# 16-bit q, k and v under a bound computed on the chip, and the context computed turned

## The chip, the cores and the metric

The kernel runs on one core of one Trainium2 chip. The metric is the device time of one execution in microseconds (us). What is compared is this kernel before and after one change.

## The reference, cut to what matters

One transformer layer with conditioning. x has 16 sequences of 128 tokens and 256 features; there are 8 query heads and one key/value head of 32 features each, and an MLP of width 1024.

```
h = ada_rms(x, cond, ln1)            # x * rsqrt(mean(x^2) + eps), times w * (1 + cond @ tw.T) per sequence
q, k, v = h @ Wq.T, h @ Wk.T, h @ Wv.T        # 8 heads, 1 head, 1 head
q, k = rope(q), rope(k)
attn = softmax(q @ k.T / sqrt(32))            # full 128 x 128 per head and sequence
x = x + (attn @ v) @ Wo.T
h = ada_rms(x, cond, ln2)
out = x + (silu(h @ Wg.T) * (h @ Wu.T)) @ Wd.T
```

## The kernel before, in words

The result has to be close to 32-bit arithmetic, so nearly every matmul is made of three: both operands are split into a high part (fp32r) and a low part, and hi*hi, hi*lo and lo*hi are added in PSUM (`three_passes`, L622 to L624). ScalarE mostly makes the high parts (an activation with Copy), VectorE or GpSimd the low parts (a subtraction).

Every engine has its program written out by hand, with semaphores between them. A sequence is called t. Attention works on one sequence at a time, the MLP on a pair of sequences m = (2m, 2m + 1). The steps of one sequence are: `project_qkv` (TensorE), `qkv_out` (ScalarE takes v out, scaled by rstd1), `rope` (VectorE, scaled by rstd1), `rope_sum`, `qk_high` and `qk_low` (q and k split), `turn_qk` (TensorE turns them so that the 32 features lie on partitions), `k_out` and `q_out` (ScalarE copies them out of PSUM), `scores`, `row_max` (VectorE, negated maximum of each row), `exps` (ScalarE, Exp with the maximum as bias), `turn_probs` (TensorE), `p_high` and `p_low` (the turned probabilities in two fp16 parts, times 4096), `context`, then the normalisation on VectorE, `project_out`, `residual`, the second norm and the turn of x2 (`turn_x2`).

The eight heads are two halves i = 0, 1 of four heads, and each half has one PSUM bank (`half0_ps`, `half1_ps`). Scores, turned probabilities and context of a half share that bank, one after the other. Sequences 0 and 1 are handled ahead of the loop, with sequence 1 in the MLP's banks; `schedule` then runs `part` once per pair. In `part`, TensorE puts MLP pieces (six matmuls each, of the MLP of the pair before) between the steps of attention: `PIECES` (L63) lists how many stand at each of eight places. So the order on TensorE is fixed, and a step that is not ready stops everything behind it. VectorE, ScalarE and GpSimd run their own fixed orders.

The context of a half is, per head, the turned probabilities as weights (128x128) and v as the moving operand: three bf16 parts of v and a column of ones, 97 columns, once for the high and once for the low part of the probabilities. VectorE then takes the reciprocal of the sum of each head (`context_sums`, L933), adds the three parts (L934) and multiplies (`normalise`, L942); TensorE turns the result (`turn_context`, L711), since `project_out` needs features on partitions.

The first microseconds wait for transfers. TensorE runs fillers there (`first_warm`, `keep_warm`) that compute nothing of use; six of them stand between `ada_scale(0)` (the conditioning scales) and the first projection.

## Time and profile before

| | |
|---|---|
| median of 3 runs | 256.85 us (255.57 to 257.86) |
| the profiled execution: its own time | 257.69 us |
| the profiled execution: its span | 255.9 us |
| TensorE matmuls busy | 245.3 us, 96% |
| VectorE busy | 181.2 us, 71% |
| ScalarE busy | 168.8 us, 66% |
| GpSimd busy | 124.3 us, 49% |

The span runs from the first to the last instruction of the profiled execution; its own time has 1.8 us around it. PE is TensorE, PEld its weight loads, DVE VectorE, ACT ScalarE, POOL GpSimd. Busy means that an instruction is in progress: matmuls overlap their neighbours in the pipeline, so the duration of one matmul (about 0.28 us) is longer than the spacing from one start to the next (about 0.12 us), and it is the spacing that counts in a dense stretch. L12 is line 12 of the kernel.

### The profile page before, as it was taken

The page shows a single profiled execution, that of the slowest core. Times are in us where ns is not written, and L with a number is a line of the kernel's source. Part 1 is how long each engine was busy: PE and PEld are TensorE (multiplying, and loading weights), DVE is VectorE, ACT ScalarE, POOL GpSimd, SP SyncE. Part 2 cuts the span into 40 slices and gives each one's busy share as a digit, 9 for nine tenths or more (in the row PEclk, how much of TensorE's full clock was granted, in tenths as well). Part 3 has the DMA queues.
Part 4 walks back from the last instruction along what each step waited for, and adds up shares of the span by engine and source line. Part 5 has one row for each costly group of instructions (what it writes and reads, how often), then busy time and mean ns, then how long its engine had stood idle before and what let it go on. Part 6 is the DMA issues. An engine that isn't in the chain of part 4 may idle for free.

```text
span 255.9 us, 6608 instructions
## 1 busy us (share of the span) xinstructions
PE 245.3 (96%) x2071; PEld 232.6 (91%) x2071; DVE 181.2 (71%) x429; ACT 168.8 (66%) x483; POOL 124.3 (49%) x223
## 2 busy tenths in 40 slices
PE   6999788999999999999999999999999999999995
PEld 2787567999999999999999999999999999999995
DVE  5589775687778778687759778678759767575352
ACT  3789796885856776677666785687656774652230
POOL 1356977179824655165714564364715661343140
PEclk9999997999999999999999999999999999999999
DMA  6894342000010000000010001000010001000101
GB/s 187 291 406 125 113 140 85 0 3 1 3 42 0 3 1 28 12 0 0 0 41 0 0 0 41 0 0 0 0 41 0 0 0 44 1 3 0 44 0 41
DMA packets 6399, 10.84 MB, mean 42 GB/s; under 512 B 1136, under 2 KB 2032, under 8 KB 6256
## 3 DMA queue, kind: packets, MB, share of 16 engines
q1 hardware_dynamic: 5952, 10.32, 11.6%
q10 hardware_dynamic: 432, 0.34, 0.5%
q8 instruction: 8, 0.13, 0.2%
q14 instruction: 7, 0.06, 0.1%
HBM read 8.55 MB, written 2.10 MB: 42 GB/s over the span
## 4 chain that ended last, share of the span: by engine, by line
PE 86%; DVE 5%; ACT 3%; issue 3%; DMA 1%; ACTq 0%
PE mlp_ps L622 18%; PE mlp_ps L623 17%; PE mlp_ps L624 17%; PE half_ps L682 5%; PE half_ps L690 5%; PE half_ps L699 4%; PE bank_b L666 2%; PE bank_a L622 2%; PE bank_a L623 2%; PE bank_a L624 2%; PE bank_a L661 2%; PE bank_b L622 2%; DMA lnw_sb<-in_ln_w_dram 1%; PE bank_a L711 1%; PE bank_b L623 1%
## 5 line engine op out<-in xcount | busy, mean ns | idle before, releaser
L622 PE MATMUL mlp_ps<-h_hi,wgu_hi 128*128 (+1 forms) x256 | 74.7, 292 | 0.0
L623 PE MATMUL mlp_ps<-h_lo,wgu_hi 128*128 (+1 forms) x256 | 71.9, 281 | 0.0
L624 PE MATMUL mlp_ps<-h_hi,wgu_lo 128*128 (+1 forms) x256 | 71.9, 281 | 0.0
L309 POOL TENSOR_TENSOR m_lo<-wgu_sb,m_hi 128x512 fp32r<-128x512 f32 x31 | 40.0, 1290 | 43.7 <-ACT m_hi L491 43.7
L622 PEld LDWEIGHTS mlp_ps<-h_hi,wgu_hi 128*128 128x128 f32 x256 | 48.6, 190 | 0.1
L623 PEld LDWEIGHTS mlp_ps<-h_lo,wgu_hi 128*128 128x128 f32 x256 | 48.6, 190 | 0.0
L624 PEld LDWEIGHTS mlp_ps<-h_hi,wgu_lo 128*128 128x128 f32 x256 | 48.3, 189 | 0.0
L983 DVE SCALAR_TENSOR_TENSOR wgu_sb<-wgu_sb,mlp_ps 128x512 f32<-128x512 f32 x32 | 22.0, 687 | 32.9 <-ACT wgu_sb L486 32.9
L446 ACT ACTIVATE probs<-half_ps,minus_max 128x128 f32<-128x128 f32 x120 | 34.4, 379 | 13.4 <-DVE minus_max L918 13.4
L622 PE MATMUL mlp_ps<-wd_hi,m_hi 128*128 128x256 f32 x128 | 38.3, 299 | 0.0
L623 PE MATMUL mlp_ps<-wd_lo,m_hi 128*128 128x256 f32 x128 | 36.1, 282 | 0.0
L624 PE MATMUL mlp_ps<-wd_hi,m_lo 128*128 128x256 f32 x128 | 35.9, 281 | 0.0
L491 ACT ACTIVATE m_hi<-wgu_sb 128x512 fp32r<-128x512 f32 x32 | 20.3, 636 | 11.7 <-DVE wgu_sb L990 11.6
L486 ACT ACTIVATE wgu_sb<-mlp_ps 128x512 f32<-128x512 f32 x32 | 19.2, 601 | 11.6 <-PE mlp_ps L624 11.0
L303 POOL TENSOR_TENSOR var<-ms,eps 128x1 f32<-128x1 f32 x16 | 3.0, 190 | 45.4 <-ACT junk L465 45.4
L624 PEld LDWEIGHTS mlp_ps<-wd_hi,m_lo 128*128 128x128 f32 x128 | 24.2, 189 | 0.0
L623 PEld LDWEIGHTS mlp_ps<-wd_lo,m_hi 128*128 128x128 f32 x128 | 24.2, 189 | 0.0
L622 PEld LDWEIGHTS mlp_ps<-wd_hi,m_hi 128*128 128x128 f32 x128 | 24.0, 188 | 0.1
L924 DVE SCALAR_TENSOR_TENSOR pT_lo<-half_ps,pT_hi 128x512 f16<-128x512 f32 x30 | 19.3, 684 | 5.8 <-ACT pT_hi L453 5.8
L990 DVE SCALAR_TENSOR_TENSOR wgu_sb<-wgu_sb,mlp_ps 128x512 f32<-128x512 f32 x32 | 21.9, 685 | 0.9
L453 ACT ACTIVATE pT_hi<-half_ps 128x512 f16<-128x512 f32 x30 | 16.5, 601 | 9.1 <-PE half_ps L690 9.1
L918 DVE TENSOR_REDUCE minus_max<-half_ps 128x4 f32<-128x512 f32 x30 | 19.3, 683 | 0.7 <-PE half_ps L682 0.6
(143 smaller groups left out, 586.0 us busy)
## 6 DMA issues: line engine op xcount, KB each, us to landing
wgu_sb<-in_wgu_dram SPq DMA_DIRECT2D x2, 1024.0 KB, 7.3
xT_sb<-in_xT_dram SPq DMA_DIRECT2D x7, 256.0 KB, 3.0
x_sb<-in_x_dram SPq DMA_DIRECT2D x7, 256.0 KB, 3.1
out_dram<-x_sb SPq DMA_DIRECT2D x7, 256.0 KB, 2.0
wd_sb<-in_wd_dram SPq DMA_DIRECT2D x1, 1024.0 KB, 10.4
tw_sb<-in_tw_dram SPq DMA_DIRECT2D x2, 256.0 KB, 3.7
wqkv_sb<-in_wqkv_dram ACTq DMA_DIRECT2D x1, 320.0 KB, 3.4
x_sb<-in_x_dram SPq DMA_DIRECT2D x2, 128.0 KB, 3.3
```

The source lines that it names most:

```text
L309: nc.gpsimd.tensor_tensor(m_lo[:, 2 * q:2 * q + 2], act_m[q % 2], m_hi[:, 2 * q:2 * q + 2].bitcast(F32), ALU.subtract).then_inc(m_lo_done, 1)
L446: e = nc.scalar.activation(probs[:, h], head_bank(t, i)[:, (h % HH) * S:(h % HH + 1) * S], ACT.Exp, bias=minus_max[:, h:h + 1])
L453: nc.scalar.activation(pT_hi[:, HH * i:HH * i + HH], head_bank(t, i).rearrange("p (h t) -> p h t", t=S), ACT.Copy, scale=P_SCALE).then_inc ...
L486: nc.scalar.activation(th, mlp_ps[:, k:k + 2, 0], ACT.Tanh, scale=0.5).then_inc(tanh_done, 1)
L491: nc.scalar.activation(m_hi[:, 2 * q:2 * q + 2], act_m[q % 2], ACT.Copy).then_inc(m_hi_done, 1)
L622: nc.tensor.matmul(out_ap, a_hi, b_hi, start=first, stop=False)
L623: nc.tensor.matmul(out_ap, a_hi, b_lo, start=False, stop=False)
L624: return nc.tensor.matmul(out_ap, a_lo, b_hi, start=False, stop=last)
L918: nc.vector.tensor_reduce(minus_max[:, half], head_bank(t, i).rearrange("p (h t) -> p h t", t=S), AX.X, ALU.max, negate=True).then_inc(max ...
L924: nc.vector.scalar_tensor_tensor(pT_lo[:, half], head_bank(t, i).rearrange("p (h t) -> p h t", t=S), P_SCALE, pT_hi[:, half], ALU.mult, AL ...
L983: nc.vector.scalar_tensor_tensor(sg, th, 1.0, mlp_ps[:, k:k + 2, 0], ALU.add, ALU.mult).then_inc(gate_done, 1)
L990: nc.vector.scalar_tensor_tensor(act_m[q % 2], sg, 0.5, mlp_ps[:, k:k + 2, 1], ALU.mult, ALU.mult).then_inc(m_done, 1)
```

## The change

q, k and v are kept in fp16 instead of fp32r and bf16. To keep them in range, a bound on the size of q, k and v is computed first. ScalarE sums the squares of each row of the weights (`qkv_weight_norms`), VectorE multiplies them by the squared conditioning scales (`bound_terms`), TensorE adds over the partitions with a matrix of ones (`bound_sum`), VectorE takes the maximum over the sequences (`unscales`), and GpSimd raises it to the power -0.5 (`scales`) and multiplies rstd1 by it, one more operation per sequence. The scores come out scaled and are put right in `exps` (scale=unscale) and behind `row_max`, which becomes a reduction, a wait and a multiplication. v is put right when the context is normalised.

The turns of q and k are 16-bit. `k_out` becomes one operation. The scores become sixteen matmuls of 128 columns, each on one half of the rows of the array (64 partitions), instead of eight of 256 columns with a block-diagonal k.

The context is computed turned: v (32 columns: high part, low part, or ones) is the weight and the probabilities move, and the four heads of a half write to four strips of 32 output partitions. That is 48 matmuls of 128 columns per sequence, in twelve rounds of four: four rounds for the context of the first half, two and two for the sums of the two halves, four for the context of the second. The sums come out repeated over the 32 features, so the reciprocal is of 128x256, and one operation multiplies context, reciprocal and v_unscale. `turn_context` and the sums of three parts are gone, and the scores of the next sequence wait for the one product of this one (ctx_done).

On VectorE, here ahead of the loop for the second sequence of a pair, behind `gate_pair`: half0_ps and half1_ps are the banks of the two halves, rden the reciprocals, ctx_n and ctx_t the normalised context. Before:

```order
L924 SCALAR_TENSOR_TENSOR pT_lo<-half1_ps,pT_hi 128x512 [waits p_hi_done]
L933 RECIPROCAL half0_ps<-half0_ps 128x4 [waits ctx_done,ctx_mm]
L934 TENSOR_REDUCE ctx_sum<-half0_ps 128x128
L933 RECIPROCAL half1_ps<-half1_ps 128x4 [waits ctx_done,ctx_mm]
L934 TENSOR_REDUCE ctx_sum<-half1_ps 128x128
L942 TENSOR_TENSOR ctx_n<-ctx_sum,half0_ps 128x128 [waits c_turned,ctx_summed,rden_done]
L942 TENSOR_TENSOR ctx_n<-ctx_sum,half1_ps 128x128 [waits c_turned,ctx_summed,rden_done]
```

Now, with the row maxima of the next sequence behind the dots:

```order
L961 SCALAR_TENSOR_TENSOR pT_lo<-half1_ps,pT_hi 128x512 [waits p_hi_done]
L968 RECIPROCAL rden<-half1_ps 128x256 [waits ctx_done,den_mm]
L976 SCALAR_TENSOR_TENSOR ctx_t<-half0_ps,v_unscale,rden 128x256 [waits c_lo_done,rden_done,ctx_mm]
...
L953 TENSOR_REDUCE raw_max<-half0_ps 128x4 [waits exp_done,scores_mm]
L956 TENSOR_SCALAR minus_max<-raw_max,unscale 128x4 [waits raw_max_done]
L953 TENSOR_REDUCE raw_max<-half1_ps 128x4 [waits exp_done,scores_mm]
L956 TENSOR_SCALAR minus_max<-raw_max,unscale 128x4 [waits raw_max_done]
```

Six small operations between p_low and what follows became two wide ones, and each row maximum is followed by a wait and a multiplication.

On VectorE at the start of the program, between the conditioning scales (ada) and the first low part of h. Before:

```order
L1088 TENSOR_SCALAR ada<-half0_ps,lnw_sb 128x16
L1078 SCALAR_TENSOR_TENSOR wqkv_lo<-wqkv_sb,wqkv_hi 128x2x256 [waits qkv_w_hi,ld_wqkv]
L1080 TENSOR_TENSOR wqkv_lo<-wqkv_sb,wqkv_hi 128x2x64
L882 SCALAR_TENSOR_TENSOR h_lo<-xT_sb,ada,h_hi 128x128 [waits ada_done,h_hi_done]
L882 SCALAR_TENSOR_TENSOR h_lo<-xT_sb,ada,h_hi 128x128
```

Now:

```order
L1119 TENSOR_SCALAR ada<-half0_ps,lnw_sb 128x16
L1128 SCALAR_TENSOR_TENSOR w_bound<-ada,w_norm 128x16 [waits norm_done,ada_done]
L1128 SCALAR_TENSOR_TENSOR w_bound<-ada,w_norm 128x16
L1109 SCALAR_TENSOR_TENSOR wqkv_lo<-wqkv_sb,wqkv_hi 128x2x256 [waits qkv_w_hi,ld_wqkv]
L1111 TENSOR_TENSOR wqkv_lo<-wqkv_sb,wqkv_hi 128x2x64
L1134 TENSOR_REDUCE bound<-half1_ps 128x1 [waits bound_mm]
L1136 TENSOR_SCALAR unscale<-bound 128x1 [waits bound_done]
L1141 CAST ident16<-ident_sb 128x128 [waits ld_ident]
L917 SCALAR_TENSOR_TENSOR h_lo<-xT_sb,ada,h_hi 128x128 [waits ada_done,h_hi_done]
```

Five operations came in ahead of h_lo, and two of them wait, for ScalarE's norms and for TensorE's sum. On TensorE the two matmuls of `bound_sum` stand between `ada_scale(0)` and the six fillers and wait for bound_in.

The diff, cut to its core:

```diff
+BOUND_SCALE = 2 * HID * 2.0**-30
+BOUND_MIN = 1e-30
...
-        q_hl = sb("q_hl", [P, NQ, 2, HD], F32R)
-        k_hl = sb("k_hl", [P, 2, 4, HD], F32R)
-        q_st = sb("q_st", [P, NQ // 2, S], F32R)
-        k_bd = sb("k_bd", [P, 2, 2, S], F32R)
-        v_parts, v_rest = [sb("v0_parts", [P, VW], BF16), sb("v1_parts", [P, VW], BF16)], sb("v_rest", [P, HD])
+        q_hl, k_hl = sb("q_hl", [P, HH, 2, 2, HD], F16), sb("k_hl", [P, 5, HD], F16)
+        ident16 = sb("ident16", [P, P], F16)
+        q_st, k_st = sb("q_st", [P, NQ // 2, S], F16), sb("k_st", [P, 2, S], F16)
+        v_parts = [sb("v0_parts", [P, 3, HD], F16), sb("v1_parts", [P, 3, HD], F16)]
...
+        def context_of(t):
+            return head_bank(t, 0)[:, 0:C * S].rearrange("p (c t) -> p c t", c=C)
+        def sums_of(t):
+            return head_bank(t, 1)[:, 0:C * S].rearrange("p (c t) -> p c t", c=C)
...
-                nc.gpsimd.tensor_tensor(rstd1[:, s:s + 1], var1[:, s:s + 1], minus_half[:], ALU.pow).then_inc(rstd1_done, 1)
+                nc.gpsimd.tensor_tensor(raw_rstd1[:, s:s + 1], var1[:, s:s + 1], minus_half[:], ALU.pow).then_inc(var1_done, 1)
...
+                nc.gpsimd.tensor_tensor(rstd1[:, s:s + 1], raw_rstd1[:, s:s + 1], qkv_scale[:], ALU.mult).then_inc(rstd1_done, 1)
...
-                nc.gpsimd.tensor_tensor(parts[:, 0:HD], v, zeros[:], ALU.add).then_inc(v_step, 1)
-                wait(pool, v_step, 3 * t + 1)
-                nc.gpsimd.tensor_tensor(v_rest[:], v, parts[:, 0:HD], ALU.subtract).then_inc(v_step, 1)
-                wait(pool, v_step, 3 * t + 2)
-                nc.gpsimd.tensor_tensor(parts[:, HD:2 * HD], v_rest[:], zeros[:], ALU.add).then_inc(v_step, 1)
-                wait(pool, v_step, 3 * t + 3)
-                nc.gpsimd.tensor_tensor(parts[:, 2 * HD:3 * HD], v_rest[:], parts[:, HD:2 * HD],
-                                        ALU.subtract).then_inc(v_done, 1)
+                nc.gpsimd.tensor_tensor(parts[:, 0], v, zeros[:], ALU.add).then_inc(v_step, 1)
+                wait(pool, v_step, t + 1)
+                nc.gpsimd.tensor_tensor(parts[:, 1], v, parts[:, 0], ALU.subtract).then_inc(v_done, 1)
...
-                for i in range(2):
-                    rows = slice(64 * i, 64 * i + 64)
-                    k = nc.scalar.activation(k_bd[rows, :, i], qkv_bank(t)[rows, 0:2 * S].rearrange("p (l t) -> p l t", l=2), ACT.Copy)
-                k.then_inc(k_ready, 1)
+                nc.scalar.activation(k_st[:], turned16(qkv_bank(t))[:, 0:2], ACT.Copy).then_inc(k_ready, 1)
...
             def c_high(t):
-                wait(act, c_turned, t + 1)
+                wait(act, ctx_done, t + 1)
...
+            def qkv_weight_norms():
+                act.wait_ge(qkv_w_hi, 1)
+                for c in range(C):
+                    norm = nc.scalar.activation(w_junk[:], wqkv_hi[:, c].bitcast(F32), ACT.Square, accum_out=w_norm[:, c:c + 1])
...
             def scores(t):
...
-                for i in range(2):
-                    if not second(t):
-                        wait(pe, ctx_done, i + 1 if isinstance(t, int) and t == 2 else 2 * (t - 1) + i + 1)
-                    for a in range(2):
-                        for l in range(2):
-                            mm = nc.tensor.matmul(head_bank(t, i)[:, a * 2 * S:(a + 1) * 2 * S], q_st[:, 2 * i + a],
-                                                  k_bd[:, l].rearrange("p h t -> p (h t)"), start=(l == 0), stop=(l == 1))
-                    mm.then_inc(scores_mm, 1)
+                if not second(t):
+                    wait(pe, ctx_done, 1 if isinstance(t, int) and t == 2 else t)
+                for r in range(HH):
+                    for l in range(2):
+                        for i in range(2):
+                            rows = slice(64 * i, 64 * i + 64)
+                            mm = nc.tensor.matmul(head_bank(t, i)[:, r * S:(r + 1) * S], q_st[rows, r], k_st[rows, l],
+                                                  start=(l == 0), stop=(l == 1))
+                            if r == HH - 1 and l == 1:
+                                mm.then_inc(scores_mm, 1)
...
+            def context(t):
+                def terms(out_ap, i, values):
+                    n = 2 * len(values)
+                    for k in range(n):
+                        p, v = (pT_hi, pT_lo)[k % 2], v_parts[second(t)][:, values[k // 2]]
+                        for j in range(HH):
+                            mm = nc.tensor.matmul(out_ap[HD * j:HD * j + HD], v, p[:, HH * i + j], start=(k == 0), stop=(k == n - 1))
+                    return mm
+                wait(pe, v_done, t + 1)
+                wait(pe, p_lo_done, 2 * t + 1)
+                terms(context_of(t)[:, 0], 0, (0, 1))
+                wait(pe, p_lo_done, 2 * t + 2)
+                terms(sums_of(t)[:, 0], 0, (2,))
+                terms(sums_of(t)[:, 1], 1, (2,)).then_inc(den_mm, 1)
+                terms(context_of(t)[:, 1], 1, (0, 1)).then_inc(ctx_mm, 2)
...
-                    turn_context(t, mid)
...
+            def bound_sum():
+                pe.wait_ge(bound_in, 1)
+                for c in range(C):
+                    mm = nc.tensor.matmul(half_ps[1][:, 4 * C * B:4 * C * B + B], ones[:], w_bound[:, c], start=(c == 0), stop=(c == C - 1))
+                mm.then_inc(bound_mm, 1)
...
             ada_scale(0)
+            bound_sum()
             first_warm(SPARE["before_qkv"])
...
-                nc.vector.tensor_reduce(minus_max[:, half], head_bank(t, i).rearrange("p (h t) -> p h t", t=S), AX.X, ALU.max,
-                                        negate=True).then_inc(max_done, 1)
+                nc.vector.tensor_reduce(raw_max[:, half], head_bank(t, i).rearrange("p (h t) -> p h t", t=S), AX.X, ALU.max,
+                                        negate=True).then_inc(raw_max_done, 1)
+                wait(dve, raw_max_done, 2 * t + i + 1)
+                nc.vector.tensor_scalar(minus_max[:, half], raw_max[:, half], unscale[:], None, ALU.mult).then_inc(max_done, 1)
...
+            def reciprocals(t):
+                wait(dve, den_mm, t + 1)
+                wait(dve, ctx_done, t)
+                nc.vector.reciprocal(rden[:], sums_of(t)).then_inc(rden_done, 1)
+            def normalise(t):
+                wait(dve, ctx_mm, 2 * t + 2)
+                wait(dve, rden_done, t + 1)
+                wait(dve, c_lo_done, t)
...
+                nc.vector.scalar_tensor_tensor(ctx_t[:], context_of(t), v_unscale[:], rden[:], ALU.mult,
+                                               ALU.mult).then_inc(ctx_done, 1)
```

## Rows read from the trace of the kernel before

**Rows 1.** The page: busy time of each engine, and the chain by engine.

```profile
PE 245.3 (96%) x2071; PEld 232.6 (91%) x2071; DVE 181.2 (71%) x429; ACT 168.8 (66%) x483; POOL 124.3 (49%) x223
...
PE 86%; DVE 5%; ACT 3%; issue 3%; DMA 1%; ACTq 0%
```

**Rows 2.** Stretches: busy (count) PE, PEld, DVE, ACT, POOL; PEclk; DMA; GB/s.

```profile
94.80:123.10 28.30, 28.13 (x255) 27.73 (x254) 21.48 (x51) 19.75 (x58) 13.92 (x27) 1.00 0.02 9
```

**Rows 3.** The list of waits, TensorE: total us, times, longest.

```profile
PE half_ps L682 <- issue: 1.4, 7, 0.4
```

**Rows 4.** Timeline of TensorE in the loop: start, us, instruction, idle before.

```profile
97.23 0.22 PE L699 MATMUL half_ps<-v_parts,pT_hi 128*128 128x97 bf16 x1
...
97.92 0.36 PE L622 MATMUL mlp_ps<-wd_hi,m_hi 128*128 128x256 f32 x1
98.12 0.28 PE L623 MATMUL mlp_ps<-wd_lo,m_hi 128*128 128x256 f32 x1
98.24 0.28 PE L624 MATMUL mlp_ps<-wd_hi,m_lo 128*128 128x256 f32 x1
...
98.72 0.38 PE L661 MATMUL bank_a<-ident_sb,k_hl 128*128 128x128 f32 x2
...
99.29 0.36 PE L622 MATMUL mlp_ps<-wd_hi,m_hi 128*128 128x256 f32 x1
...
100.71 1.19 PE L682 MATMUL half_ps<-k_bd,q_st 128*128 128x256 f32 x8 [0.17 <-issue]
101.74 0.28 PE L622 MATMUL mlp_ps<-h_hi,wgu_hi 128*128 x1
```

**Rows 5.** Timeline of VectorE in the same stretch.

```profile
97.89 0.19 DVE L933 RECIPROCAL half_ps<-half_ps 128x4 f32<-128x4 f32 x1 [0.55 <-PE half_ps L699]
97.99 0.53 DVE L934 TENSOR_REDUCE ctx_sum<-half_ps 128x128 f32<-128x384 f32 x1
...
99.42 0.74 DVE L963 SCALAR_TENSOR_TENSOR h_lo<-mlp_ps,ada,h_hi 128x128 f32 x2
...
102.26 1.28 DVE L918 TENSOR_REDUCE minus_max<-half_ps 128x4 f32<-128x512 f32 x2
104.21 0.42 DVE L952 TENSOR_TENSOR x_sb<-x_sb,bank_b 128x256 f32 x1 [0.67 <-PE bank_b L624]
106.14 0.69 DVE L983 SCALAR_TENSOR_TENSOR wgu_sb<-wgu_sb,mlp_ps 128x512 f32<-128x512 f32 x1 [1.51 <-ACT wgu_sb L486]
```

**Rows 6.** Groups by line, VectorE: form, count; busy us, mean ns; idle before.

```profile
L918 DVE TENSOR_REDUCE minus_max<-half_ps 128x4 f32<-128x512 f32 x30 | 19.3, 683 | 0.7 <-PE half_ps L682 0.6
...
L963 DVE SCALAR_TENSOR_TENSOR h_lo<-mlp_ps,ada,h_hi 128x128 f32 x20 | 6.5, 347 | 0.4 <-issue 0.3
L947 DVE TENSOR_TENSOR cT_lo<-bank_a,cT_hi 128x256 fp32r<-128x256 f32 x14 | 5.9, 421 | 3.1 <-ACT cT_hi L459 3.1
L933 DVE RECIPROCAL half_ps<-half_ps 128x4 f32<-128x4 f32 x30 | 5.6, 187 | 5.7 <-PE half_ps L699 5.6
```

**Rows 7.** Timelines of ScalarE and TensorE in the pair.

```profile
99.22 0.77 ACT L435 ACTIVATE k_bd<-bank_a 64x256 fp32r<-64x256 f32 x2 [1.30 <-PE bank_a L661]
...
120.98 1.17 ACT L446 ACTIVATE probs<-half_ps,minus_max 128x128 f32<-128x128 f32 x4
...
122.95 1.04 PE L690 MATMUL half_ps<-ident_sb,probs 128*128 128x128 f32 x8
```

**Rows 8.** Timeline of all engines at the start.

```profile
5.16 0.29 ACT L562 ACTIVATE wqkv_hi<-wqkv_sb 128x128 fp32r<-128x128 f32 x1
...
5.54 1.89 PE L831 MATMUL half_ps<-cond_sb,tw_sb 128*128 128x16 f32 x8 [0.79 <-DMA lnw_sb<-in_ln_w_dram]
...
7.27 2.72 PE L636 MATMUL mlp_ps<-pT_hi 128*128 128x512 f16 x6
...
7.50 0.56 POOL L269 TENSOR_TENSOR rstd<-var,minus_half 128x1 f32<-128x1 f32 x1
7.53 0.38 DVE L1088 TENSOR_SCALAR ada<-half_ps,lnw_sb 128x16 f32<-128x16 f32 x2 [1.35 <-PE half_ps L831]
```

180 lines of the change are left out of this document (89 added, 91 removed).

## The prediction

> **What bounds the kernel now.** I read the page's busy shares first, then its chain. TensorE is busy 96% of a span of 255.9 us, and it carries 86% of the chain that ended last [rows 1]. The stretches come next: one turn of the loop (two sequences, called a pair here) takes 28.3 us, with TensorE busy 28.13, VectorE 21.48, ScalarE 19.75 and GpSimd 13.92 of them, at a granted clock of 1.00 [rows 2]. So in the loop TensorE sets the pace and the others have 7 to 14 us of slack per pair. The list of waits agrees: the only one of TensorE's that comes back in every pair is 1.4 us in seven pieces at the scores [rows 3]. A microsecond taken from TensorE is worth a microsecond only as long as VectorE, whose slack is smallest, does not become late at a point where TensorE waits for it. The whole prediction hangs on that.
>
> **TensorE's own work, per sequence.** Durations are start to start, as matmuls overlap [rows 4].
> - Context: sixteen matmuls of 97 columns take 97.92 - 97.23 = 0.69 us, 43 ns each, 0.44 ns a column. Now there are 48 of 128 columns, 56 ns each at that rate. If the four strips of a round run side by side it is 12 x 56 = 0.68 us; if not, 48 x 56 = 2.7 us. I take 0.90 (75 ns a round), near the lower end, because the present pair of weight load and matmul already fits in 43 ns: +0.2.
> - Turning q and k: the six 32-bit turns last from 98.72 to 99.29, 0.57, and behind such a change the second matmul comes 0.20 after the first (97.92 to 98.12) where 0.12 is usual (98.12 to 98.24), so 0.65 in all. Six 16-bit ones of 128 columns at 56 ns are 0.34, and some of the 0.08 may stay: -0.27 (bounds -0.1 and -0.31).
> - Scores: eight of 256 columns, 100.71 to 101.74, 1.03 us. Sixteen of 128 columns, in pairs on the two halves of the rows, are 0.45 if a pair overlaps and 0.90 if not. I take 0.58, nearer the first for the same reason as above: -0.45.
> - Turning the context, two 32-bit turns at 0.57/6 = 0.10 and the 0.08 behind them, 0.28, and the wait of 0.17 ahead of the scores goes over into the one below: gone, -0.28.
> - Changes between full array, row halves and column strips, four per sequence. No row shows one. The bounds are nothing and the part of a matmul's 0.28 that now hides under its neighbour, 0.16 each. I take 0.10 for all four, nearest the 0.08 that a change to turns costs.
> Sum: -0.7 us per sequence, -1.4 per pair, if TensorE alone decides.
> The Trainium skill, "TensorE: Matmul & The Clock Gate", in the part on why a gap is 56 ns, holds that start to start never drops below about 25 ns; 48 x 25 = 1.2 us in place of my 0.90, which would put the sum at 264. The smallest spacing in this trace is 43 ns, so no row decides it.
>
> **VectorE's work, per sequence.** Removed: two reciprocals, two sums, two products, from 97.89 to 99.42, 1.53 us [rows 5]. Added:
> - One reciprocal of 128x256. Before it was 128x4. The trace brackets it so: 128x512 takes 683 ns and 128x256 takes 421, so an ordinary operation is 158 ns and 1.03 ns an element [rows 6]; 256 elements would be 0.42. But the 128x4 reciprocal takes 187, 25 more than 158 + 4, or 6 ns extra an element; and the sum behind it starts 0.10 us later [rows 5], 8 ns an element over the 0.07 that lies between starts otherwise. That is 7 to 9 ns an element, 2.0 to 2.4 us. I take 2.2, since two rows point there; 0.42 stays as the other end and is a rival.
> - One scaled product of 128x256 with a pointer scalar: 347 ns for 128 such elements [rows 6], 0.13 more for 256: 0.48.
> - The row maxima: two reductions lie 0.60 apart now, 1.28 in all [rows 5]. Each is now waited for and then rescaled: 0.68 + 0.05 + about 0.17, twice, 1.8: +0.5.
> Sum: -1.53 + 2.2 + 0.05 + 0.48 + 0.5 = +1.7 us, 3.4 per pair: VectorE goes from 21.5 to about 24.9 of 28.3. It still fits; the order is what hurts.
>
> **The wait that appears.** scores(t+1) write into the banks that hold the context and its sums, so they wait for ctx_done. First sequence of a pair: context starts at 97.23. The sums are complete after 32 of 48 matmuls, 0.6, plus 0.16 for the last to land: 98.0. Reciprocal to 100.2, product to 100.75, scores at 100.8. TensorE has two MLP pieces (six matmuls at 0.12, 0.71 each) and the turns of q and k ahead of the scores: 97.23 + 0.9 + 0.1 + 0.71 + 0.42 + 0.71 = 100.07, and so idles 0.7 us. The scores start 0.1 later than the present 100.71 and gain only their own 0.45: -0.35. Behind the late product on VectorE stand the correction of h2 in two operations, the two final additions (finish), c_low and both row maxima; c_low ends near 102.5, and the projection that needs it would start at 102.8: covered by 0.3. The idle 0.67 and 1.51 us further on [rows 5] absorb most of the 1.8, but not all: the gate pair of 106.14 comes about 0.35 later, and p_low of the second sequence already stands directly behind such work. So that context doesn't start earlier, its scores come only 0.15 earlier than now, and with their own 0.45 some 0.6 has been won. The exponentials behind them end at 122.15 today; their probabilities are turned from 122.95, the second half of them from about 123.4 [rows 7]. The later product (0.3), the maxima (0.5) and the residual that ScalarE has to see between the two groups of exponentials push them back by about 1.0, to 123.2, while TensorE would now want the second half at 122.8. Net of a pair: **-0.2 us**, between -1.0 (strips at their lower end, less lateness) and +1.0 (1.2 us of context).
>
> **ScalarE, GpSimd and the queues.** k_out is one operation in place of two that take 0.77 together [rows 7]: -0.4. c_high now waits for ctx_done straight, 0.4 later in the first half, with norm1_high behind it; its reader stands in VectorE's queue behind c_low anyway. split_v loses two small operations and rstd1 gains one, on an engine that is idle for half of the pair, so less work there, not more. All of it counts nothing under TensorE's 28 us; without that cover it would be a small gain. No DMA and no SyncE instruction moves.
>
> **Before the loop.** The new bound stands on the only path there is. ada ends at 7.91 [rows 8]. The norms of the weights on ScalarE are over by then (wqkv_hi ends near 5.45, two squares with their reads 1.4). Two small products to 8.3; the two matmuls with ones are four passes of the kind of which eight take 7.27 - 5.54 = 1.73 now, 0.22 each: 9.2. TensorE waits for them with six fillers and the first projection queued behind, so all these start 1.9 us later. VectorE's reduction, scaling and the 16-bit identity put h_lo about 1.25 later, inside that. GpSimd's extra power, and the two powers behind it (0.56 each), give rstd1 at about 11.4, still ahead of the projection's end. Then three sequences pass with VectorE on the chain, +0.7 each once the dropped turn (0.6) and k_out (0.4) are taken off 1.7: +2.0. Together +3.9, between +1 and +6.
>
> **Sum.** The profiled execution took 257.69 us for its span of 255.9. Seven pairs give -1.4, the start +3.9: 260.2 against 257.69. The median shown is 0.8 lower, 256.85, which makes 259.4; I say **260**. The last sequences and the final MLP I leave as they are.
>
> **The rivals.**
> 1. The strips don't overlap. For it: no row shows any overlap of matmuls. Against it: only that the array is addressed in disjoint parts. Context 2.7 (+2.0), scores 0.90 (-0.13), other savings -0.57: +1.3 per sequence, and the reciprocal hides under it. 257.7 + 14 x 1.3 + 6.5 = 282. Decides from about 1.2 us of context on. Chance 0.10.
> 2. Each change of array layout exposes the full 0.16. Half of it falls in the idle 0.7 of the first sequence; the rest is +0.8 per pair: 266. Chance 0.08. The Trainium skill, "TensorEngine Tiling (Array Packing)", Key Properties, has it that "changing tiling mode (not just tile) drains the TensorE"; by that rule this rival is the outcome, and no row here shows such a change.
> 3. **The other side:** the reciprocal takes 1.03 ns an element, 0.42 us. Its place is VectorE between sums and product; product done 1.1 us after the sums, while TensorE has 2 us of work ahead of the scores; it turns where the reciprocal stays under 1.4 us. Then -0.73 x 14 and a start of +1.5: 249. For it: a 4-element row can be long for other reasons, as it writes to PSUM. Against it: two measures agree. Chance 0.20.
> 4. Long reciprocal, but matmul work at all lower bounds and the maxima hidden: -1.0 per pair, start +1: 252. Chance 0.14.
>
> **Numbers.** My forecast has 0.48, from 255 to 265. One per cent, 2.6 us, is about what can be told from no change; the forecast lies on that edge, so 0.28 slower and 0.20 same. Rivals 1 and 2 are slower, 0.18. Rival 3 is faster 0.18 and same 0.02; rival 4 faster 0.08, same 0.06. Faster 0.26, same 0.28, slower 0.46. The range 249 to 268 takes in the forecast, rival 2, most of 4 and about half of 3: 0.8.
>
> **What would show it.** The reciprocal's mean (2.0 to 2.4, or 0.4); the time from the first strip matmul to the next MLP matmul (0.9, or 2.7); TensorE idle ahead of the scores, released by VectorE's ctx_t, about 0.7 in first sequences; VectorE near 25 us per pair; the first projection 1.9 us later. I am wrong if the reciprocal is short, if strips queue up, or if the start absorbs the bound.

## The result, and the profile after

The changed kernel takes 264.39 us (median of 4 runs, 263.29 to 266.08) against 257.36 us (4 runs, 255.57 to 258.06) of the kernel before: ratio 1.028, 95% interval 1.024 to 1.032, slower. The forecast was 260, 3.2 us above the 256.85 shown then: slower, as it came, and the range of 249 to 268 holds the time, but the step is 7.0 us, more than twice the one forecast.

The page of the changed kernel, busy time and chain, answers to [rows 1]:

```profile
PE 239.8 (91%) x2683; PEld 218.9 (83%) x2683; DVE 196.7 (74%) x404; ACT 172.6 (65%) x471; POOL 117.7 (45%) x208
...
PE 47%; DVE 19%; ACT 12%; issue 8%; DVEq 1%; ACTq 1%
```

TensorE has 5.5 us less to do, and its share of the chain fell from 86% to 47%; VectorE's rose from 5% to 19% and ScalarE's from 3% to 12%. Stretches, with the columns of [rows 2]: five before the loop, and one pair.

```profile
30.00:35.00 5.00, 1.64 (x46) 1.23 (x38) 4.61 (x6) 1.48 (x5) 3.38 (x4) 0.94 0.53 152
35.00:40.00 5.00, 3.53 (x16) 2.70 (x16) 2.29 (x8) 3.51 (x11) 1.64 (x5) 0.50 0.47 159
40.00:45.00 5.00, 3.64 (x31) 2.62 (x30) 3.91 (x10) 3.92 (x13) 3.29 (x4) 0.87 0.02 8
45.00:50.00 5.00, 3.33 (x62) 2.75 (x63) 3.59 (x6) 3.67 (x11) 4.30 (x9) 0.81 0.00 0
...
92.00:120.20 28.20, 27.09 (x344) 25.66 (x336) 22.83 (x46) 20.05 (x57) 12.98 (x25) 1.00 0.03 10
```

A pair in the middle of the loop takes 28.20 us where it took 28.24 (the start of the scores of one sequence to that of the sequence two later), with TensorE idle for 1.1 us of it instead of 0.17 [rows 2]. So a steady pair wins and loses nothing, and most of the loss lies ahead of the loop: the scores of sequence 3 start at 51.72 us, where they started at 44.72. The spans of the two profiled executions differ by 8.4 us (264.3 and 255.9). Of these 7.0 lie ahead of the scores of sequence 3, 0.6 between them and the scores of the last sequence (213.55 before, 221.14 now), nearly all of it in the first pair, and 0.8 behind those. Between 30 and 35 us TensorE is busy for 1.64 of 5 us and VectorE for 4.61.

In one pair of the loop, TensorE's context, which answers to [rows 4]. Columns: start, us, instruction, idle before.

```profile
104.87 0.28 PE L659 MATMUL mlp_ps<-wd_hi,m_lo 128*128 128x256 f32 x1
105.09 0.24 PE L737 MATMUL half_ps<-pT_hi,v_parts 128*32 128x128 f16 x4
105.16 0.23 PE L737 MATMUL half_ps<-pT_lo,v_parts 128*32 128x128 f16 x4
...
105.87 0.38 PE L657 MATMUL mlp_ps<-wd_hi,m_hi 128*128 128x256 f32 x1
106.10 0.28 PE L658 MATMUL mlp_ps<-wd_lo,m_hi 128*128 128x256 f32 x1
...
106.69 0.28 PE L696 MATMUL bank_a<-ident,k_hl 128*128 128x128 f16 x2
...
107.01 0.36 PE L657 MATMUL mlp_ps<-wd_hi,m_hi 128*128 128x256 f32 x1
...
108.27 0.62 PE L718 MATMUL half_ps<-k_st,q_st 64*128 64x128 f16 x16 [0.30 <-DVE ctx_t L976]
109.21 0.38 PE L657 MATMUL mlp_ps<-h_hi,wgu_hi 128*128 x1 [0.32 <-DVE x_sb L1028]
```

The 48 strip matmuls take 105.87 - 105.09 = 0.78 us; their rounds of four start about 56 ns apart, 65 if the step to the next matmul is counted in. The spacing into them and behind them is 0.22 and 0.23 where 0.12 is usual. The turns of q and k take 0.32. TensorE waits twice for VectorE here, 0.30 us ahead of the scores and 0.32 behind them, for the final addition that frees the MLP's bank.

Groups by line (form, count; busy us, mean ns; idle before), which answer to [rows 6]:

```profile
L968 DVE RECIPROCAL rden<-half_ps 128x256 f32<-128x256 f32 x15 | 26.4, 1757 | 8.3 <-PE half_ps L737 8.3
...
L956 DVE TENSOR_SCALAR minus_max<-raw_max,unscale 128x4 f32<-128x4 f32 x32 | 12.5, 390 | 1.1
...
L470 ACT ACTIVATE probs<-half_ps,minus_max,unscale 128x128 f32<-128x128 f32 x120 | 45.3, 467 | 23.0 <-DVE minus_max L956 23.0
```

The reciprocal takes 1.76 us. The scaling of the row maxima, four elements a row, has a mean of 0.39 us, and the exponentials have 0.467. Of waits, the list has for TensorE (us, times, longest):

```profile
PE half_ps L727 <- ACT probs L470: 4.4, 9, 0.7
PE mlp_ps L737 <- DVE pT_lo L961: 2.3, 1, 2.3
PE bank_b L657 <- DVE cT_lo L981: 2.2, 1, 2.2
...
PE mlp_ps L657 <- DVE x_sb L1028: 1.9, 6, 0.3
PE half_ps L718 <- DVE ctx_t L976: 1.8, 6, 0.3
```

The longest sum is not the forecast wait for ctx_t (1.8 us in six pieces of at most 0.3) but the turn of the probabilities waiting for the exponentials. The wait for x_sb, as long as that for ctx_t, is new too.

### The profile page after: what moved, and what is told of

It reads as the page before. It is cut to its first block, busy times and chain, and to the rows that moved or that the text cites. A ratio compares the mean times of both kernels' runs of the same rounds, so it can differ in the third digit from the quotient of the medians.

```text
span 264.3 us, 7719 instructions
## 1 busy us (share of the span) xinstructions
PE 239.8 (91%) x2683; PEld 218.9 (83%) x2683; DVE 196.7 (74%) x404; ACT 172.6 (65%) x471; POOL 117.7 (45%) x208
## 4 chain that ended last, share of the span: by engine, by line
PE 47%; DVE 19%; ACT 12%; issue 8%; DVEq 1%; ACTq 1%
PE mlp_ps L657 12%; PE mlp_ps L659 11%; PE mlp_ps L658 11%; DVE rden L968 6%; ACT probs L470 6%; PE half_ps L737 3%; PE half_ps L727 3%; DVE raw_max L953 2%; DVE h_lo L917 2%; DVE minus_max L956 2%; ACT h_hi L439 1%; PE mlp_ps L768 1%; DVE h_lo L996 1%; DVE pT_lo L961 1%; ACT q_st L464 1%
## 5 line engine op out<-in xcount | busy, mean ns | idle before, releaser
L657 PE MATMUL mlp_ps<-h_hi,wgu_hi 128*128 (+1 forms) x256 | 75.9, 296 | 2.3 <-DVE x_sb L1028 1.9
L470 ACT ACTIVATE probs<-half_ps,minus_max,unscale 128x128 f32<-128x128 f32 x120 | 45.3, 467 | 23.0 <-DVE minus_max L956 23.0
L657 PEld LDWEIGHTS mlp_ps<-h_hi,wgu_hi 128*128 128x128 f32 x256 | 48.8, 190 | 5.0 <-issue 2.9
L968 DVE RECIPROCAL rden<-half_ps 128x256 f32<-128x256 f32 x15 | 26.4, 1757 | 8.3 <-PE half_ps L737 8.3
L953 DVE TENSOR_REDUCE raw_max<-half_ps 128x4 f32<-128x512 f32 x30 | 20.5, 684 | 1.4 <-PE half_ps L718 1.4
L727 PE MATMUL half_ps<-ident_sb,probs 128*128 128x128 f32 x120 | 17.3, 277 | 4.4 <-ACT probs L470 4.4
## 6 DMA issues: line engine op xcount, KB each, us to landing
xT_sb<-in_xT_dram SPq DMA_DIRECT2D x7, 256.0 KB, 3.0
x_sb<-in_x_dram SPq DMA_DIRECT2D x7, 256.0 KB, 3.2
out_dram<-x_sb SPq DMA_DIRECT2D x7, 256.0 KB, 2.0
tw_sb<-in_tw_dram SPq DMA_DIRECT2D x2, 256.0 KB, 3.6
```

The lines of the kernel that those rows point to most:

```text
L470: e = nc.scalar.activation(probs[:, h], head_bank(t, i)[:, (h % HH) * S:(h % HH + 1) * S], ACT.Exp, bias=minus_max[:, h:h + 1], scale=unsc ...
L657: nc.tensor.matmul(out_ap, a_hi, b_hi, start=first, stop=False)
L727: mm = nc.tensor.transpose(head_bank(t, i)[:, h * S:(h + 1) * S], probs[:, HH * i + h], ident_sb[:])
L953: nc.vector.tensor_reduce(raw_max[:, half], head_bank(t, i).rearrange("p (h t) -> p h t", t=S), AX.X, ALU.max, negate=True).then_inc(raw_m ...
L968: nc.vector.reciprocal(rden[:], sums_of(t)).then_inc(rden_done, 1)
```

## The experiments

All ratios of the experiments are against the kernel before on the same chip, with their 95% interval; "us" is the median. "The change" below is the changed kernel, and each experiment starts from it unless something else is said. "Pair" is the period in the loop and "start" the start of the scores of sequence 3, both from the profiled execution.

| run | ratio | us | pair | start |
|---|---|---|---|---|
| kernel before | 1 | 257.4 | 28.24 | 44.7 |
| changed kernel | 1.028 (1.024 to 1.032) | 264.4 | 28.20 | 51.7 |
| e1_unturned | 0.994 (0.990 to 0.998) | 256.0 | 27.19 | 48.5 |
| e1_short_recip | 1.003 (0.999 to 1.007) | 258.6 | 27.57 | 48.8 |
| e1_plow_first | 1.033 (1.026 to 1.039) | 265.6 | 28.21 | 49.1* |
| e1_no_bound | 1.023 (1.017 to 1.030) | 263.3 | 28.24 | 49.7* |
| e2_max_on_act | 1.031 (1.024 to 1.038) | 265.5 | 27.94 | 51.5 |
| e2_best1 | 0.985 (0.978 to 0.992) | 253.7 | 26.85 | 47.4 |
| e2_plain_exps | 1.004 (1.000 to 1.007) | 258.2 | 27.47 | 47.4* |
| e2_strips_series | 1.031 (1.022 to 1.040) | 265.7 | 28.28 | 51.0 |
| e3_sub_turned | 1.028 (1.024 to 1.031) | 264.4 | 27.91 | 52.4 |
| e3_sub_best | 0.990 (0.986 to 0.994) | 254.8 | 27.28 | 46.7* |
| e3_ceiling | 0.958 (0.954 to 0.961) | 246.2 | 26.64 | 41.1 |
| e3_warm | 1.027 (1.020 to 1.034) | 264.3 | 28.22 | 49.3* |
| e4_before_pointer | 1.008 (1.003 to 1.013) | 259.2 | 28.12 | 45.5 |
| e4_before_max | 1.018 (1.013 to 1.023) | 261.9 | 28.56 | 48.2 |
| e4_unturned_plain | 0.976 (0.971 to 0.980) | 250.9 | 26.80 | 45.9* |
| e4_turned_ceiling | 0.994 (0.989 to 0.999) | 255.6 | 27.49 | 45.5* |
| e5_best2 | 0.974 (0.970 to 0.978) | 250.7 | 26.62 | 46.1* |
| e5_turned_short | 0.964 (0.961 to 0.968) | 248.0 | 26.89 | 42.8 |

"Start" carries a chance part of up to 2 us: the eight small matmuls of ada near 5.5 us take 1.89 us in some executions and 1.06 in others (marked *), for kernels that are alike up to there. Medians and periods are therefore weighed first. Theory A and theory B are the two outcomes that each expectation sets against each other.

**Is it the turned context?** Context as before the change, the rest of the change kept:

```diff
-                            mm = nc.tensor.matmul(out_ap[HD * j:HD * j + HD], v, p[:, HH * i + j], start=(k == 0), stop=(k == n - 1))
+                        mm = nc.tensor.matmul(head_bank(t, i)[:, h * VW:(h + 1) * VW], part_of_p[:, HH * i + h],
+                                              v_parts[second(t)][:], start=(k == 0), stop=(k == 1))   # VW = 65
```

> 16-bit q, k and v under the bound as in the change, but the context as before: probabilities as weights, v as moving data of 65 columns (two 16-bit parts and ones), the 128x4 reciprocals, the products and the two turns of the context. Theory A, the loss is VectorE's turned chain (reciprocal 1.76 and product 0.48 us ahead of the scores): TensorE keeps -0.27 for the turns of q and k and -0.45 for the scores, so a pair falls by 1.0 to 1.4 us below 28.2, the start keeps only the bound's +1.9: 257.4 + 2.5 - 7 x 1.2 = about 251. Theory B, the loss is the longer exponentials (0.46 against 0.38 us) and the two-step row maxima, both of which stay here: a pair stays at 28.0 to 28.3 and the time is 259 to 261.

8.4 us faster than the change, and slightly below the kernel before, but 5 us short of theory A. The pair fell by 1.0 and the start stayed 3.8 us late, 1.9 more than the bound's share. So part of the loss is not in the turned context.

**The reciprocal's length.**

```diff
-                nc.vector.reciprocal(rden[:], sums_of(t)).then_inc(rden_done, 1)
+                nc.vector.tensor_copy(rden[:], sums_of(t)).then_inc(rden_done, 1)
```

> The changed kernel with the reciprocal of the sums left out: a plain copy of the same 128x256 stands in its place, so the context is scaled by the sums. It should take 0.42 us for 1.76. Theory A, the length of the reciprocal sets the time: 1.3 us won in each of three sequences of the start and 0.4 to 0.7 us per pair: 264.4 - 4 - 4 = 256 to 257. Theory B, the exponentials and row maxima set the loop's pace: only the start wins, 1.5 to 4 us, and a pair stays within 0.2 us of 28.2: 260 to 263.

1.757 became 0.424 us, and 5.8 us were won: 0.63 per pair and about 3 before the loop. The time lies between the two theories, nearer A.

**The order of VectorE's queue before the loop** (`p_low(1, 1)` moved ahead of `reciprocals(0)`).

> The changed kernel with one move on VectorE before the loop: the low part of the second sequence's probabilities, second half, ahead of the first sequence's reciprocal and product. Theory A, the order of that queue costs the start 2.3 us at the second context: that context's second half starts at about 30.1 in place of 32.4, its sums and reciprocal follow, and 1.5 to 2.3 us are won at the end: 262 to 263. Theory B, VectorE's work as a sum sets the start, whatever its order: the reciprocal moves behind by 0.6 us and the time stays at 264 to 265.

Nothing was won. The wait of 2.3 us at the context is gone, but the next ones take its place. TensorE's waits there, in the kernel with that move:

```profile
31.51 0.39 PE L657 MATMUL bank_b<-wo_hi,cT_hi 128*128 128x256 f32 x1 [2.53 <-DVE cT_lo L981]
...
34.67 0.58 PE L657 MATMUL bank_b<-wo_hi,cT_hi 128*128 128x256 f32 x1 [2.18 <-DVE cT_lo L981]
```

Each of the two projections behind waits for reciprocal, product and low part of its own sequence. This move in the order is not what was missing, and theory A falls; other orders were not run.

**The bound** (`qkv_weight_norms`, `bound_sum`, `bound_terms` and `unscales` left out, scale 1.0; GpSimd's power and its product with rstd1 stay).

> The changed kernel with the computation of the bound left out: the weights' norms on ScalarE, the products and the four matmuls with ones are gone, and the scale is the constant 1.0 set at the start. Theory A, the bound stands on the only path: the first projection starts at 9.4 in place of 11.4, and 1.9 us are won at the end: 262.5. Theory B, the start is bound further on by VectorE and the transfers, which don't wait for the bound: 0 to 0.8 us won, 263.6 to 264.4.

1.1 us less, with overlapping intervals: between the theories, and no more than noise allows. The bound puts off the first projection by 1.97 us (11.40 against 9.43) in the change, but not all of it reaches the end.

**The scaling of the maxima on ScalarE.** This one came from rows of the changed kernel, VectorE and GpSimd in the same stretch:

```profile
97.49 1.29 POOL L337 TENSOR_TENSOR m_lo<-wgu_sb,m_hi 128x512 fp32r<-128x512 f32 x1 [1.23 <-ACT m_hi L515]
97.91 0.89 DVE L956 TENSOR_SCALAR minus_max<-raw_max,unscale 128x4 f32<-128x4 f32 x1
...
99.43 0.23 DVE L956 TENSOR_SCALAR minus_max<-raw_max,unscale 128x4 f32<-128x4 f32 x1
```

The same operation takes 0.23 us at 99.43, and 0.89 at 97.91 while GpSimd works; it ends at 98.80, GpSimd's at 98.78. The same comes back in every later pair (at 126.09, 154.30, 182.53 and 210.77), and takes 1.25 us at 70.89. The Trainium skill, "SBUF — State Buffer", Who interferes with whom, has this as a rule: copies, casts and tensor_scalar from SBUF to SBUF can enter a mode that takes a port pair shared with GpSimd, and whichever starts first holds it for its whole instruction. The rows agree: the two operations end within 0.02 us of each other.

```diff
-                nc.vector.tensor_scalar(minus_max[:, half], raw_max[:, half], unscale[:], None, ALU.mult).then_inc(max_done, 1)
+                nc.scalar.activation(minus_max[:, half], raw_max[:, half], ACT.Copy, scale=unscale[:]).then_inc(max_done, 1)
```

> The changed kernel with one operation moved: the scaling of the row maxima (128x4) from VectorE to ScalarE, directly ahead of the exponentials. Theory A, the scaling on VectorE waits for GpSimd's running operation whenever one is under way (0.89 and 1.25 us in place of 0.23, ending with that operation): on ScalarE it takes about 0.2 each time, the exponentials of the first sequence of each pair start 0.6 us earlier and a pair falls by 0.4 to 0.6, the start by 0.5 to 1: 260 to 261. Theory B, the long ones are covered by other work: a pair stays at 28.2 and the time at 264 to 265.

The pair fell by 0.26, but the time did not fall measurably (the intervals overlap): ScalarE's operation takes 0.30 us, and it stands ahead of every group of exponentials.

**The same and an earlier projection, context as before.**

```diff
             qkv_weight_low()
+            norm1_low(0, 0)
             unscales()
             ident_half()
-            norm1_low(0, 0)
```

> 16-bit q, k, v with the context as before the change (256.0 us), plus two changes: the scaling of the maxima on ScalarE, and at the start the low part of h for the first projection ahead of the reduction and scaling of the bound on VectorE, with two fillers of TensorE for six. Theory A, both waits are on the path: a pair falls from 27.2 to 26.7 and the start by 1.5 to 2.5 us: 249 to 251. Theory B, TensorE's work alone sets the pair now: 27.1, and only the start wins: 253.5 to 255.

253.7 us is theory B's time, and the pair lies between the two: it fell by 0.34 to 26.85, and in that stretch the list has no wait of TensorE. The first projection starts at 9.57 us with the bound still there (slow ada, as in the change's 11.40).

**The pointer scale of the exponentials** (left out in the kernel without the bound).

> The changed kernel without the computation of the bound (263.3 us), and with the exponentials without their pointer scale, which is 1.0 there. Theory A, the pointer costs 0.09 us for each exponential and the group of four stands on the path from the scores to the turned probabilities: 0.35 us per group, a pair falls by 0.3 to 0.7: 258.5 to 261. Theory B, ScalarE's slack covers it: the duration falls to 0.38 and the time stays within 0.8 us of 263.3.

5.1 us less than e1_no_bound, slightly more than theory A allowed, with 0.77 won per pair. The group of exponentials in that kernel, against 467 above:

```profile
L470 ACT ACTIVATE probs<-half_ps,minus_max 128x128 f32<-128x128 f32 x120 | 34.4, 379 | 21.9 <-DVE minus_max L954 21.9
```

88 ns for each, four in a row per half. The Trainium skill, "ScalarE: Activation LUTs", What ACT_TABLE_LOAD costs, gives 93 ns for each pointer operand of an activation; the rows agree.

**Do the strips run side by side?** The loops over strip and term exchanged, so that all terms of a strip come one after the other.

> The changed kernel with the 48 matmuls of the context in another order: all terms of one strip one after the other, then the next strip, in place of one term of each of the four strips in turn. Theory A, only neighbouring matmuls on different strips run side by side: 57 ns each in place of 14, the context takes about 2.7 us in place of 0.8, and the time is 280 to 290. Theory B, the strips' rate does not depend on the order: the context takes 0.8 to 1.0 us and the time stays at 264 to 265.

Theory B. In that kernel's timeline rounds of four still start 56 ns apart, and the 48 matmuls take 148.33 - 147.51 = 0.82 us:

```profile
147.51 0.27 PE L737 MATMUL half_ps<-pT_hi,v_parts 128*32 128x128 f16 x4
147.57 0.26 PE L737 MATMUL half_ps<-pT_lo,v_parts 128*32 128x128 f16 x4
...
148.13 0.27 PE L737 MATMUL half_ps<-pT_lo,v_parts 128*32 128x128 f16 x4
148.33 0.39 PE L657 MATMUL mlp_ps<-h_hi,wgu_hi 128*128 x1
```

A row with the high and one with the low part take turns four by four, although the program has them one by one on the same strip. So the strips run side by side, whichever order the program gives.

**Subtraction on VectorE, one exponential per half**, in two kernels:

```diff
-                nc.vector.tensor_scalar(minus_max[:, half], raw_max[:, half], unscale[:], None, ALU.mult).then_inc(max_done, 1)
+                nc.vector.tensor_tensor(heads_ps, heads_ps, raw_max[:, half].unsqueeze(2).broadcast_to([P, HH, S]),
+                                        ALU.add).then_inc(max_done, 1)
```

> The changed kernel with the softmax's middle in another form: VectorE subtracts the unscaled row maxima in place (128x512, about 0.68 us a half) and ScalarE takes the exponential of a half as one operation of 128x512 with the pointer scale (about 0.7), in place of the scaling of the maxima (0.23 to 1.25) and four exponentials (1.5). Theory A, both the pointer's price in each exponential and the wait for GpSimd stand on the path that closes the loop: a pair falls from 28.2 to 27.0 to 27.4 and the start by 1.5 to 3: 254 to 257. Theory B, VectorE, fuller by 1.8 us per pair (24.6 of 28), takes over: a pair stays at 28.0 or more and the time is 262 to 266.

> The same middle of the softmax in the kernel with 16-bit q, k, v, the context as before the change and the earlier first projection (253.7 us with the four exponentials and the scaling on ScalarE). Theory A, TensorE's own work sets the loop there (26.85 a pair, no wait of TensorE): the loop stays at 26.8 and only the start wins 1 to 2 us: 252 to 253. Theory B, ScalarE's load still held the loop: 26.3 to 26.5 a pair and 249 to 250.

Neither won. The first is theory B's time, with a pair of 27.91; the second lies above both theories. The subtraction takes 0.70 and the exponential 0.69 us, so a half needs 1.39 in place of 0.23 + 1.50, yet VectorE rises to 25.1 us in a stretch of 28.2 in the first, and the pair of the second is 0.43 longer than that of e2_best1. Here VectorE's time was worth more than ScalarE's.

**TensorE's savings alone.** No bound, plain exponentials, maxima in one operation, context as before:

> 16-bit q and k under no bound, exponentials without pointer scale, the row maxima in one operation, the context as before the change with v of 65 columns: the change's savings on TensorE for q and k alone, without its costs. My sum for these is -0.27 and -0.45 per sequence, and about 0.1 for the shorter v: -1.4 to -1.6 per pair, 26.7 to 26.9, and a start as before: 257.4 - 7 x 1.5 = 247. Theory B, a shorter scores part wins nothing because ScalarE or VectorE closes the loop anyway: 27.2 or more, 250 to 253.

Theory A: 246.2 where 247 was expected, 26.64 a pair, and TensorE's clock is granted in full (mean 0.999).

**The clock** (18 more fillers between 30 and 42 us in the changed kernel).

> The changed kernel with 18 more fillers on TensorE before the loop, in its idle stretches between 30 and 42 us. Theory A, the low clock (0.50 to 0.87 from 35 to 55 us) costs time of its own: it stays near 1.00 and 1.5 to 3 us are won: 261.5 to 263. Theory B, TensorE isn't what those stretches wait for: the clock rises and the time stays within 0.8 us of 264.4, or grows by up to 1 where a filler is in the way.

Theory B for the time. These stretches of that run answer to those above:

```profile
35.00:40.00 5.00, 4.61 (x43) 3.56 (x42) 3.41 (x8) 3.34 (x11) 3.93 (x9) 1.00 0.36 119
40.00:45.00 5.00, 2.32 (x29) 1.48 (x27) 4.12 (x11) 5.00 (x17) 3.25 (x4) 1.00 0.29 92
45.00:50.00 5.00, 4.90 (x83) 4.30 (x71) 3.59 (x7) 3.09 (x9) 2.02 (x7) 0.66 0.01 3
```

The clock was 1.00 for 0.50 between 35 and 40 us, and the median is the same. Later it fell all the same, to 0.66, behind a stretch in which TensorE was busy for 2.32 of 5 us. A gain from the clock is not seen; the interval of this kernel's ratio is wide enough to hide up to 2 us, and what the fillers themselves cost was not measured apart.

**Each small cost alone, in the kernel before** (a column of ones as pointer scale; a multiplication by ones behind each row maximum).

> The kernel before with one addition: each exponential takes a pointer scale, a column of ones. Theory A, the pointer makes each exponential 0.09 us longer and a group of four stands on the path from scores to probabilities: 0.2 to 0.7 us per pair, more before the loop, where these groups have no cover: 259 to 263. Theory B, as forecast, TensorE's 28.13 of 28.24 us and ScalarE's slack hide it: 257.4 to 258.2.

> The kernel before with one addition: the row maxima go into a tile of their own and are then multiplied by a column of ones on VectorE (128x4), as in the change. Theory A, this operation waits for GpSimd's running one where there is one (up to 1.25 us) and delays the exponentials: 0.2 to 0.6 us per pair and 1 us before the loop: 259.5 to 262. Theory B, hidden: 257.4 to 258.2.

Alone the pointer costs 0.8%, 2.1 us, none of it in the steady pairs (they are even 0.12 shorter). The profile has 0.7 of it ahead of the scores of sequence 3 and 0.7 in the first pair. The multiplication costs 1.8%, 4.6 us: 0.32 per pair and 3.4 before the loop. There too it ends with GpSimd's operation:

```profile
94.00 1.30 POOL L310 TENSOR_TENSOR m_lo<-wgu_sb,m_hi 128x512 fp32r<-128x512 f32 x1 [1.45 <-ACT m_hi L492]
94.42 0.91 DVE L922 TENSOR_SCALAR minus_max<-raw_max,unscale 128x4 f32<-128x4 f32 x1
```

**The maxima put back into e3_ceiling.**

> The kernel of 246.2 us (16-bit q and k, no bound, plain exponentials, context as before) with the two-step row maxima put back, scale 1.0. Theory A, the wait for GpSimd is the dearer one of the two: 250 to 252, and a pair 26.9 to 27.1. Theory B, the pointer scale is the dearer one: 247 to 248.5, and a pair 26.6 to 26.8.

4.7 us, in the middle of theory A's time, though the pair, 0.16 longer, is theory B's: most of the rest is ahead of the loop.

**The turned context alone** (against e3_ceiling), and **with a copy for the reciprocal.**

> The changed kernel without the bound, with plain exponentials and the row maxima in one operation: against the kernel of 246.2 us only the turned context stands in it (48 matmuls on strips, reciprocal of 128x256, product). Theory A, the reciprocal on the path that closes the loop costs as much alone as beside the others: a pair 27.1 to 27.4, the start 2 to 3 us longer: 252 to 255. Theory B, with the exponentials short the reciprocal is hidden under TensorE's work: a pair 26.6 to 26.8, 248 to 250.

> The changed kernel without bound, with plain exponentials and the maxima in one operation (255.6 us), and with a plain copy in place of the reciprocal of 128x256, so the context is scaled by the sums. Theory A, the reciprocal's length is the whole price of the turned context: it falls to the 246.2 us of the same kernel with the context as before, or 1 to 2 below: 245 to 247, a pair 26.4 to 26.7. Theory B, part of the price is elsewhere (the product of 0.48 us and one wait where two halves overlapped before): 248 to 251, a pair 26.9 to 27.2.

The turned context alone costs 9.4 us, a little more than theory A had for it; with a copy in place of the reciprocal 7.6 of them are gone. The remaining 1.8 are theory B's, at its lower edge (248.0 us, a pair of 26.89). That kernel has a pair of 26.89, and no wait of TensorE in it.

**What the scaling waits for.** This is e1_unturned with the earlier projection of e2_best1 and the scaling in another form:

```diff
-                nc.vector.tensor_scalar(minus_max[:, half], raw_max[:, half], unscale[:], None, ALU.mult).then_inc(max_done, 1)
+                nc.vector.scalar_tensor_tensor(minus_max[:, half], raw_max[:, half], unscale[:], head_bank(t, i)[:, 0:HH],
+                                               ALU.mult, ALU.bypass).then_inc(max_done, 1)
```

> 16-bit q, k, v under the bound, context as before, the earlier first projection, and the scaling of the maxima on VectorE again, but as an operation with a second tensor operand, four columns of the scores' bank in PSUM, which it passes over: only one operand of it then lies in SBUF. Theory A, the 128x4 scaling is long because it needs what GpSimd's operation holds: in this form it always takes 0.20 to 0.25 us, none takes 0.6 or more; a pair takes 26.8 to 27.0, the start is 1 to 2 us shorter than with the scaling on ScalarE, and the time is 251 to 253. Theory B, it waits for something else that happens to end with GpSimd's operation: some still take 0.6 to 1.3 us, a pair 27.2, and the time is 254 to 256.

Theory A. Shortest, median and longest of 30 such operations in ns, then first and last start:

```profile
L967 DVE SCALAR_TENSOR_TENSOR minus_max<-raw_max,unscale,half_ps x30: 217/219/221, 17.9 to 209.0; 128x4 f32<-128x4 f32 x30
```

None is long any more. The form of the operation and the place of its second operand were changed together, so which of the two does it stays open. At 250.7 us, ratio 0.974, this kernel beats both the kernel before and the changed one, with the bound kept.

## Why the prediction was right or wrong

The step that failed is the path from the scores to the probabilities: the sum had nothing for the pointer scale of the exponentials, and the runs showed 5.1 us for it. With it failed the term for the maxima, which had only their length. A walk from the kernel before to the changed one, by the differences of the ratios times 257.4 us, has each step to 1 to 2 us; that of the bound lies within its noise:

| step | us | from |
|---|---|---|
| 16-bit q and k, v of 65 columns | -10.9 | before to e3_ceiling |
| turned context without the reciprocal's length | +1.8 | to e5_turned_short |
| the reciprocal's length | +7.6 | to e4_turned_ceiling |
| scaling of the maxima | +2.5 | to e2_plain_exps |
| pointer scale of the exponentials | +5.1 | to e1_no_bound |
| the bound | +1.2 | to the changed kernel |

The parts depend on the order in which they are taken: the maxima cost 2.5 here, 4.7 with the context as before, and 4.6 when they are added to the kernel before; the pointer scale costs 2.1 when it is added to the kernel before.

- **TensorE's sum** (-0.7 per sequence) came out, by some luck in its terms. Where TensorE waits for nothing (e5_turned_short) a pair is 1.35 shorter; 1.4 was forecast. The context takes 0.78 (forecast 0.90), the turns 0.32 and the longer spacing behind (0.38), the scores 0.55 in e5_turned_short (0.58). The changes of layout were under-sized: I had 0.10 for all four of a sequence, and the rows have about 0.1 for each, ahead of and behind the context, and ahead of and behind the scores of second sequences (spacings of 0.21 and 0.22). Rival 1 is out (its other savings of -0.57 should be -0.45 by the list above it, which makes it 284 and changes nothing), and rival 2, with 0.16 for each change, is out by the pair. The Trainium skill's rule, "TensorEngine Tiling (Array Packing)", Key Properties, is that changing the mode drains the array; here a change costs no more than that 0.1. 48 matmuls in 0.78 us are 16 ns each. The Trainium skill, "TensorE: Matmul & The Clock Gate", in the part on why a gap is 56 ns, has about 25 as the least from start to start; on strips the measurement is below it and decides. But the comparison was with 97 columns. With v of 65 columns the context as before takes 0.49 (e3_ceiling, 91.43 to 91.92) and its turn 0.28 by my estimate from [rows 4]: 0.77, what the strips take, and the pair of e3_ceiling is even 0.25 shorter than that of e5_turned_short. So against that form turning the context saved TensorE nothing.
- **The reciprocal** was over-sized, 2.2 for 1.76 (6.2 ns an element above the 0.158 of an ordinary operation, where I had 7 to 9); a rate read from 128x4 rows came out too high. Rivals 3 and 4 are out, 4 because the maxima are not hidden. That its damage does not need a full VectorE was right: VectorE has 22.8 of 28.2 us and the reciprocal still costs 7.6. But I had 24.9 for VectorE. Of the difference 0.9 is the reciprocal's size, and another 1.0 an operation that the prediction did not look at, x2n (see the maxima below).
- **The wait at the scores** for ctx_t exists, but is 0.3, not 0.7, as the reciprocal is shorter. A second one of 0.32 stands behind the scores, for the final addition: I had put that among the work behind the late product, but not as a wait of TensorE.
- **The maxima** failed. I charged their length (0.17 each) and not that a small operation in SBUF waits for GpSimd's 1.29 us one. The maxima of the kernel before are reduced from PSUM and never show it, but its trace does in another TENSOR_SCALAR with data in SBUF, x2n. It takes 0.34 us in one sequence of a pair and 1.38 in the other, where it starts 0.07 us behind GpSimd's operation:

```profile
108.38 1.30 POOL L309 TENSOR_TENSOR m_lo<-wgu_sb,m_hi 128x512 fp32r<-128x512 f32 x1 [2.15 <-ACT m_hi L491]
108.45 1.38 DVE L958 TENSOR_SCALAR x2n<-x_sb,rstd 128x256 f32 x1
...
122.89 0.34 DVE L958 TENSOR_SCALAR x2n<-x_sb,rstd 128x256 f32 x1
```

The groups of x2n, in the kernel before and in the changed one:

```profile
L958 DVE TENSOR_SCALAR x2n<-x_sb,rstd 128x256 f32 x10 | 8.6, 862 | 0.0
...
L991 DVE TENSOR_SCALAR x2n<-x_sb,rstd 128x256 f32 x10 | 3.4, 344 | 0.0
```

In the changed kernel x2n has moved out from under GpSimd, which frees 1.0 us of VectorE per pair, and the scaling of the maxima has come under it.
- **The exponentials** are the step that failed most: I counted the pointer scale as nothing. It is 0.088 us each, 0.35 per half, on the path from scores to probabilities. In my sum for the loop the exponentials ended where they end today plus the others' lateness; the 0.7 of two halves was missing.
- **The loop**: -0.2 a pair forecast, -0.04 measured in the steady pairs. That these are close is luck: a smaller reciprocal and the shorter x2n stood against the exponentials and the GpSimd wait, both of which I had left out. The first pair is 0.6 longer than before.
- **The start** (+3.9 forecast): the scores of sequence 3 are 7.0 late. The bound's 1.9 at the first projection was right (1.97), though about 1.2 of it is left at the end, within noise. For the three sequences behind I charged 0.7 each net of savings. There TensorE does not cover the others, and what was added shows: the pointer scale with 2.3 (e1_no_bound to e2_plain_exps), the reciprocal with about 3, and two GpSimd waits with about 0.4 each (the scaling takes 0.65 at 21.07 us and 0.59 at 42.84). These 3.1 us are the largest part of what the forecast missed; the rest lies in the pairs (-0.2 each forecast) and behind the last scores.
- **The clock** was not in the forecast, and e3_warm shows no share for it, to within 2 us.

Open: why a pointer scale alone shortens a pair of the kernel before by 0.12, and by which chain the multiplication lengthens it by 0.32 when TensorE hardly waits there. For the first there is a trace: in e4_before_pointer x2n takes 0.343 us on average where it took 0.862 in the kernel before, so the later exponentials have moved it out from under GpSimd. That this is what shortens the pair is not shown. In e2_plain_exps, e3_ceiling and e5_turned_short x2n is long again (0.856 to 0.863), so the steps of the walk hold such shifts too.

## What to carry to other kernels

Charge a small added operation by what it touches: for its length, for every pointer operand of an activation, and for a GpSimd operation that may be running when a VectorE operation has all its operands in SBUF; one operand in PSUM and a two-input form avoided that here. Look through the trace before for one operation with two lengths: it names such a price ahead of the change. Slack of an engine in the loop says nothing about the part before the loop, where the same operations can stand on the only path. And compare a new layout with the best form of the old one: a shorter v gave what turning the context was meant to give, without the long reciprocal.
